# Output rows of nodes without edges: all made in the gathering part of the last stage

## The chip, the cores and the metric

The kernel runs on one core of a Trainium2 chip. Its time is the device time of one launch in microseconds. The engines are TensorE (PE, with its weight loads as PEld), VectorE (DVE), ScalarE (ACT), GpSimd (POOL) and SyncE (SP, which issues most transfers); sixteen DMA engines move the data.

## The reference

Four graph layers follow each other on 100000 nodes of 128 numbers, with 50000 edges that are sorted by their target. Behind each layer stands a residual and a layer norm. The last two layers are what matters here:

```python
x = _layernorm(x + L0(x)); x = _layernorm(x + L1(x))            # layers 0 and 1
# layer 2: one self loop a node, norm = 1/sqrt(deg_src * deg_dst)
h = x @ W2; agg = segment_sum(h[src] * norm[:, None], dst)       # edges and loops
x = _layernorm(x + relu(agg + b2))
# layer 3
h = x @ W3; agg = segment_sum(h[src] * edge_weight[:, None], dst)
y = agg + b3
y = (y - mean(y)) * rsqrt(var(y) + 0.001) * gamma + beta
out = _layernorm(x + relu(y))
```

A node that is no edge's target has `agg = 0` in layer 3, so its `relu(y)` is the same row for all such nodes, the default row. Its output is the layer norm of its own row of x3 (x before layer 3) plus that row. The kernel writes this to all rows of the output, and then overwrites those of the nodes that have edges.

## The kernel before

Nodes are taken in 196 blocks of 512 rows, edges in 98 blocks of 512 (`EB`), each as 4 times 128 rows. The stages run one after the other: a setup, `nodes01`, `edges1`, `nodes23`, `edges2` (the second edge stage, layer 2) and `edges3` (the last stage, layer 3). In a stage each engine has its own program: a list of steps, one a block, in the order in which the code stands, tied to the others by semaphores. No scheduler and no pool decides the order. `t.back(k)` in a step is the block k steps ago (ahead of it, if k is negative), so the lags `TO_...` set which blocks one step works on. `two_loops` runs the steps of the last stage, the middle of its two parts as loops.

**Second edge stage.** For each block POOL gathers 4 x 128 rows of a table by index (`gather`, L191), DVE adds the block's own rows (`t_both`, L1992), PE transposes, DVE scans along the edges, PE multiplies with the weights, DVE and ACT add the residual and norm it, SP stores. The ring of gathered rows has 8 blocks. Beside this, the stage makes the default rows of the first 49 of the 98 pairs of node blocks, one half (a block of 512 rows) a step: SP loads a pair of x3 (512 KB) every other step, DVE copies the half's 512 norm factors and adds the default row in place (`default_half`, L1841 and L1842, at the step's end), ACT scales it with four activations (`default_half_out`, L1853, one step later), SP stores the pair to the output (512 KB).

**Last stage.** It has two parts. In the gathering part (steps 0 to 97) POOL gathers with a ring of 4 blocks: the gather of block t waits until DVE has multiplied block t-4 by its edge weights (`u_weighted`, L2211). DVE, PE and ACT make y of each block, and SP stores it as `y_rows`. Beside this go the default rows of pairs 49 to 97, one half a step, four halves ahead of the step (`EARLY = 4`); SP loads and stores a pair every other step. In the scattering part SP loads y and the residual's rows again; DVE and ACT do both norms of a block (`u_n`, `u_res`, L227), and POOL scatters 4 x 128 rows to the output (`scatter`, L198). This part's steps on DVE and ACT begin at step 92 (`TO_NORM`), so steps 92 to 97 hold work of both parts. POOL's first scatter comes behind its last gather, and ahead of it stands a wait for all stores of default rows (`e == 0` in its program), since both write the same tensor.

SP's order in a step of the last stage: the row of flags for the scan (`u_cont`), the load of a pair of x3, the store of a pair, the store of y, then the loads of the second part.

Of the kernel before, what the change touches and what calls it, by code (L numbers as in the profile page):

```python
# [11 lines left out]
P = 128  # L12
H = 128
G = 4
BLK = G * P
# [9 lines left out]
DMA = 16  # L25
# [20 lines left out]
class Turn:  # L46
# [32 lines left out]
    def live(self, n):  # L79
        return not self.fixed or 0 <= self.b < n  # L80
# [16 lines left out]
def after(eng, sem, count, most=None):  # L97

    if isinstance(count, int):
        count = count if most is None else min(count, most)  # L100
        if count <= 0:
            return
    eng.wait_ge(sem, count)
# [17 lines left out]
def pair_rows_of(table):  # L121

    return table.rearrange("(b p h j) f -> b p h (j f)", p=P, h=2, j=G)
# [1734 lines left out]
def edges2(nc, tab, s, ring, to_edges2, out, NB, EB):  # L1858


    with ExitStack() as ctx:
        def sb(name, shape, dt=F32):
            return ctx.enter_context(nc.sbuf_tensor(name, shape, dt))

        def ps(name):
# [2 lines left out]
        sem = phase_semaphores(nc, ctx, "edges2", sum(to_edges2.values(), []))  # L1868
        RING, UNROLL, FIRST, LOOP_TO = 8, 8, 16, EB // 8 * 8
        TO_SCAN, TO_PRODUCT, TO_GROW, TO_SUM, TO_ROOT, TO_APPLY, TO_STORE = 2, 3, 3, 4, 5, 6, 9  # L1870
        TO_DEFAULT = 1
        STEPS = EB + TO_APPLY

        rows, own, cont, sdeg = ring["rows"], ring["own"], ring["cont"], sb("t_sdeg", [9 * G, 8, P], BF16)
# [2 lines left out]
        od, v, o = sb("t_od", [P, 4, G, H]), sb("t_v", [P, 4, G, H]), sb("t_o", [P, 4, G, H])  # L1877
        st = sb("t_st", [P, 4, G, 3])
        guard, sd, rs, nm = (sb(f"t_{m}", [P, 4, G]) for m in ("guard", "sd", "rs", "nm"))
        x3, default_o, rs3 = sb("t_x3", [P, 4, 2 * G, H]), sb("t_default", [P, 4, 2 * G, H]), sb("t_rs3", [P, 8, G])  # L1880
        bank_s, bank_o = ps("t_ps_s"), ps("t_ps_o")

        rows_in, own_in, cont_in = to_edges2["rows_in"], to_edges2["own_in"], to_edges2["cont_in"]
# [3 lines left out]
         scaled, applied) = (sem(m) for m in (  # L1887
             "added", "turned", "scanned", "picked", "product", "grown", "summed", "counted", "guarded", "rooted",
             "inverted", "scaled", "applied"))
        x3_in, default_saved = [sem(f"x3_in{i}") for i in range(4)], [sem(f"default_saved{i}") for i in range(4)]  # L1890
        defaulted, default_ready = sem("defaulted"), sem("default_ready")
        own_v, o_v = rows_of(tab["t2"][NB * BLK:, :]), rows_of(tab["t3"][NB * BLK:, :])
        x3_v, default_v = pair_rows_of(tab["t3"][0:NB * BLK, :]), pair_rows_of(out[0:(NB - 2) * BLK, :])
        sdeg_v = tab["sdeg"].rearrange("r (b j p) -> b j r p", j=G, p=P)
        block = ctx.enter_context(nc.Block())

        @block.sync
        def _(sp):
            def pair(tile, m):
                return tile[:, m % 4].rearrange("p (h j) f -> p h (j f)", h=2)  # L1900

            for m in range(4):
                sp.dma_start(pair(x3, m), x3_v[m]).then_inc(x3_in[m], DMA)
            for t in range(EB + TO_STORE):
                if t < EB:
                    if t >= 7:
                        after(sp, added, t - 7)
                        after(sp, grown, t - 7)
                        sp.dma_start(own[:, t % 8], own_v[t]).then_inc(own_in[t % 8], DMA)
                        after(sp, scanned, t - 7)  # L1910
                        sp.dma_start(cont[:, t % 8, :],
                                     tab["cont"][:, t * BLK:(t + 1) * BLK].broadcast_to([P, BLK])).then_inc(cont_in[t % 8], DMA)
                    after(sp, product, t - 7)
                    sp.dma_start(sdeg[:, t % 8, :], sdeg_v[t]).then_inc(sdeg_in[t % 8], DMA)
                m = t // 2 + 1
                if t % 2 == 0 and 4 <= m < EB // 2:
                    after(sp, default_ready, 2 * (m - 4) + 2)
                    sp.dma_start(pair(x3, m), x3_v[m]).then_inc(x3_in[m % 4], DMA)
                m = (t - 5) // 2
                if t % 2 == 1 and live(m, EB // 2):  # L1920
                    sp.wait_ge(default_ready, 2 * m + 2)
                    sp.dma_start(default_v[m], pair(default_o, m)).then_inc(default_saved[m % 4], DMA)
                e = t - TO_STORE
                if live(e, EB):
                    sp.wait_ge(applied, e + 1)
                    sp.dma_start(o_v[e], o[:, e % 4]).then_inc(saved[e % 4], DMA)
            for q in range(4):
                sp.wait_ge(saved[q], DMA * len(range(q, EB, 4)))
                sp.wait_ge(default_saved[q], DMA * len(range(q, EB // 2, 4)))

        @block.gpsimd
        def _(pool):
# [24 lines left out]
        @block.scalar  # L1957
        def _(act):
            def step(t):
                e = t.back(TO_ROOT)  # L1960
                if e.live(EB):
                    act.wait_ge(guarded, e.b + 1)
                    after(act, inverted, e.b - 3)
                    nc.scalar.activation(sd[:, e.of(4), :], guard[:, e.of(4), :], ACT.Sqrt).then_inc(rooted, 1)
                e = t.back(TO_GROW)
                if e.live(EB):
                    act.wait_ge(own_in[e.of(8)], landed(8, e))
                    act.wait_ge(picked, e.b + 1)
                    after(act, summed, e.b - 3)
                    for j in range(G):  # L1970
                        i = nc.scalar.activation(od[:, e.of(4), j, :], own[:, e.of(8), j, :], ACT.Copy,
                                                 scale=degs[:, e.of(4), j:j + 1])
                    i.then_inc(grown, 1)
                e = t.back(TO_APPLY)
                if e.live(EB):
                    act.wait_ge(scaled, e.b + 1)
                    if e.past(4):
                        act.wait_ge(saved[e.of(4)], landed(4, e.back(4)))
                    scale_shift(nc, o[:, e.of(4)], v[:, e.of(4)], rs[:, e.of(4), :], nm[:, e.of(4), :]).then_inc(applied, 1)
                u = t.back(TO_DEFAULT)  # L1980
                if u.live(EB):
                    default_half_out(nc, act, default_o, x3, rs3, u, default_saved, defaulted, default_ready, s)
            staggered(act, FIRST, LOOP_TO, STEPS, UNROLL, step)

        @block.vector
        def _(dve):
            def step(t):
# [27 lines left out]
                if e.live(EB):  # L2015
# [11 lines left out]
                    nc.vector.scalar_tensor_tensor(guard[:, e.of(4), :], st[:, e.of(4), :, SQUARES], 1.0 / H,  # L2027
                                                   s["epsdeg"][:, bass.ds(e.b * G, G)],
                                                   ALU.mult, ALU.add).then_inc(guarded, 1)
                if t.live(EB):  # L2030
                    default_half(nc, dve, x3, rs3, t, 0, x3_in, default_ready, defaulted, s)
            staggered(dve, FIRST, LOOP_TO, STEPS, UNROLL, step)


# [16 lines left out]
def edges3(nc, tab, s, out, NB, EB, LAST):  # L2051


    with ExitStack() as ctx:
# [3 lines left out]
        def ps(name):  # L2058
            return [ctx.enter_context(nc.psum_tensor(f"{name}{i}", [P, G, P], F32)) for i in range(4)]

        sem = phase_semaphores(nc, ctx, "edges3")
        RING, UNROLL, FIRST = 4, 8, 16
        TO_SCAN, TO_PRODUCT, TO_COPY = 3, 4, 5
        EARLY = 4
        TO_NORM = EB // 4 * 4 - 4
        TO_SUM, TO_OUT, TO_SCATTER = TO_NORM + 1, TO_NORM + 2, TO_NORM + 5
        FILL_TO, DRAIN, DRAIN_TO = TO_NORM - 4, TO_NORM + 20, (TO_NORM + EB) // 8 * 8 - 8
# [14 lines left out]
            for m in ("own_in", "cont_in", "scattered", "x3_in", "o_saved", "y_saved", "y_in"))  # L2082
# [2 lines left out]
             "weighed", "turned", "scanned", "product", "y_copied", "defaulted", "o_ready", "countedA", "rootedA",  # L2085
             "invertedA", "scaledA", "appliedA", "gained", "moved", "summed", "countedB", "rootedB", "invertedB",
             "scaledB", "appliedB"))
        NP, DONE = NB // 2, EB // 2
        own_v, y_v = rows_of(tab["t3"][NB * BLK:, :]), rows_of(tab["y3"])
        x3_v = pair_rows_of(tab["t3"][0:NB * BLK, :])  # L2090
        o_v = pair_rows_of(out[0:(NB - 2) * BLK, :])
# [4 lines left out]
        def _(sp):  # L2096
# [5 lines left out]
            for t in range(-2, EB + TO_SUM):  # L2102
                if live(t, EB):
                    after(sp, scanned, t - 3)
                    sp.dma_start(cont[:, t % 4, :],
                                 tab["cont"][:, t * BLK:(t + 1) * BLK].broadcast_to([P, BLK])).then_inc(cont_in[t % 4], DMA)
                m = (t + 9) // 2
                if t % 2 == 1 and 4 <= m < NP - DONE:
                    sp.wait_ge(o_ready, 2 * (m - 4) + 2)
                    sp.dma_start(pair(x3, m), x3_v[DONE + m]).then_inc(x3_in[m % 4], DMA)  # L2110
                m = (t + 1) // 2
                if t % 2 == 1 and live(m, NP - DONE):
                    sp.wait_ge(o_ready, 2 * m + 2)
                    if DONE + m == NP - 1:
                        sp.dma_start(o_last, pair(o, m)[0:LAST // (2 * G)]).then_inc(o_saved[m % 4], DMA)
                    else:
                        sp.dma_start(o_v[DONE + m], pair(o, m)).then_inc(o_saved[m % 4], DMA)
# [50 lines left out]
        def _(act):  # L2168
            def step(t, fill, drain):
# [23 lines left out]
                if drain and e.live(EB):  # L2193
# [1 line left out]
                    if e.past(4):  # L2195
                        act.wait_ge(scattered[e.of(4)], landed(4, e.back(4), G))
                    scale_shift(nc, res[:, e.of(4)], v[:, e.of(4)], rsB[:, e.of(2), :], nmB[:, e.of(2), :]).then_inc(appliedB, 1)
                u = t.back(-EARLY)
                if fill and u.live(EB):
                    default_half_out(nc, act, o, x3, rs3, u, o_saved, defaulted, o_ready, s)  # L2200
            for u in range(EARLY):
                default_half_out(nc, act, o, x3, rs3, Turn(u // UNROLL, u % UNROLL, UNROLL), o_saved, defaulted, o_ready, s)
            two_loops(act, FIRST, FILL_TO, DRAIN, DRAIN_TO, STEPS, UNROLL, step)

# [1 line left out]
        def _(dve):  # L2206
            def step(t, fill, drain):
# [22 lines left out]
                if fill and e.live(EB):  # L2230
# [4 lines left out]
                    nc.vector.tensor_tensor_scan(run[:, e.of(4), :], cont[:, e.of(4), :], flat(bank_s[e.of(4)]),  # L2235
                                                 initial=run[:, e.back(1).of(4), BLK - 1:BLK] if e.past(1) else 0.0,
                                                 op0=ALU.mult, op1=ALU.add).then_inc(scanned, 1)
                u = t.back(-EARLY)
                if fill and u.live(EB):
                    default_half(nc, dve, x3, rs3, u, DONE * 2 * G, x3_in, o_ready, defaulted, s)  # L2240
                e = t.back(TO_NORM)
                if drain and e.live(EB):
                    k = e.of(2)
# [7 lines left out]
                if drain and e.live(EB):  # L2251
# [10 lines left out]
                    after(dve, scaledB, e.b - 1)  # L2262
                    after(dve, rootedB, e.b - 1)
                    stats_of(nc, stB[:, k], v[:, e.of(4)]).then_inc(countedB, 1)
            for u in range(EARLY):
                default_half(nc, dve, x3, rs3, Turn(u // UNROLL, u % UNROLL, UNROLL), DONE * 2 * G, x3_in, o_ready, defaulted, s)
            two_loops(dve, FIRST, FILL_TO, DRAIN, DRAIN_TO, STEPS, UNROLL, step)

# [51 lines left out]
```

## Time and profile before

| what | value |
|---|---|
| median of 3 runs | 5339.41 us (5339.17 to 5340.63) |
| profiled execution, its own time | 5351.55 us |
| its span | 5349.8 us |
| second edge stage, first gather to last (392) | 3747.5 to 4260.2 us |
| last stage, gathers (392) | 4286.6 to 4811.8 us |
| last stage, scatters (392) | 4812.1 to 5340.6 us |
| DMA traffic of the whole kernel | 1239.08 MB, mean 232 GB/s |

All times in the rows below count from the start of the span of that one execution. The view by stretches gives the busy time of each engine in a stretch, with the number of its instructions, the granted TensorE clock as a share of full speed, the mean busy share of the DMA engines and what they moved. In a group of instructions, out<-in names the tiles; t_ is the second edge stage, u_ the last; `u_x` is a tile of x3, `u_o` one of finished default rows, `u_res` finished rows of nodes with edges. An idle time is followed by what ended it; "issue" is time in which the engine waited for nothing that the profile shows. Busy time of an engine that is not the bottleneck costs nothing by itself.

### The profile page before, as it was taken

Reading aid. Unit: us, or ns where it says so; the run is one execution under the profiler, and the core shown is the slowest. Engines: PE = TensorE matmul, PEld = TensorE weight load, DVE = VectorE, ACT = ScalarE, POOL = GpSimd, SP = SyncE. Lnnn points to the kernel's source line nnn. Section 1 sums busy time; section 2 is a strip of 40 time slices with the busy share of each in tenths; the row PEclk is TensorE's granted clock in tenths of the full one; section 3 lists DMA queues with packets and bytes.
Section 4 is the critical chain, followed back from the end, with each engine's and each line's share of the span. In section 5 each row is a group of like instructions: output and inputs, shape, how many; then the busy total and the mean of one; then the engine's idle time right before and its main releaser. Section 6 shows DMA issues by size and latency. Waiting matters only on the chain. (4 is left out here: it accounts for less than half of the span.)

```text
span 5349.8 us, 82636 instructions
## 1 busy us (share of the span) xinstructions
PE 4167.1 (78%) x18166; PEld 2591.6 (48%) x18166; DVE 4294.2 (80%) x8844; ACT 3558.1 (67%) x9029; POOL 4032.8 (75%) x4129
## 2 busy tenths in 40 slices
PE   6999999999999879999999888888577745550000
PEld 3555555555555434444444688887355434440000
DVE  7899989899998658888888899999788844457776
ACT  3676676766767536666666688888688843346665
POOL 6778777787877677777776477777777677777777
PEclk9999999999999989999999999999555566765555
DMA  7889888888888548777777799999799866774443
GB/s 191 214 222 228 226 224 226 223 227 226 224 227 224 160 123 244 208 205 206 210 204 205 263 376 380 376 377 363 257 282 284 253 218 215 223 227 149 136 136 102
DMA packets 1057579, 1239.08 MB, mean 232 GB/s; under 512 B 554590, under 2 KB 724120, under 8 KB 1057334
## 3 DMA queue, kind: packets, MB, share of 16 engines
q1 hardware_dynamic: 952406, 1085.72, 64.3%
q0 software_dynamic: 100352, 149.23, 13.2%
q10 hardware_dynamic: 4576, 1.60, 0.1%
q14 instruction: 181, 1.48, 0.1%
q8 instruction: 64, 1.05, 0.1%
HBM read 648.66 MB, written 438.76 MB: 203 GB/s over the span
## 5 line engine op out<-in xcount | busy, mean ns | idle before, releaser
L191 POOL DMA_INDIRECT u_rows<-t_rows,home_cols x392 | 406.0, 1036 | 145.6 <-issue 118.3
L1220 POOL DMA_INDIRECT ring_rows<-t_rows,home_cols x384 | 417.0, 1086 | 119.4 <-issue 88.2
L198 POOL DMA_INDIRECT out<-u_res,scatter_cols x392 | 407.1, 1039 | 121.7 <-issue 118.1
L191 POOL DMA_INDIRECT ring_rows<-t_rows,home_cols x400 | 396.9, 992 | 130.5 <-issue 115.3
L857 ACT ACTIVATE p_s<-p_ps,cols 128x512 f32<-128x512 f32 x588 | 401.6, 683 | 140.0 <-PE p_ps L833 78.8
L735 POOL DMA_INDIRECT home<-edge_row_cols,scatter_cols x392 | 396.5, 1012 | 119.2 <-issue 119.2
L728 POOL DMA_INDIRECT p_xs<-in_x,src_cols x388 | 390.6, 1007 | 123.2 <-issue 116.1
L728 POOL DMA_INDIRECT p_xd<-in_x,dst_cols x388 | 395.6, 1019 | 107.5 <-issue 102.3
L1229 POOL DMA_INDIRECT home_cols<-home,src_cols x376 | 376.2, 1000 | 111.5 <-issue 86.0
L227 ACT ACTIVATE p_o<-p_v,p_nm,p_rs 128x128 f32<-128x128 f32 x784 | 321.7, 482 | 181.8 <-DVE p_nm L972 181.8
L212 DVE BATCH_NORM_STATS2 r_counts<-r_v 128x6 f32<-128x256 f32 x980 | 373.2, 422 | 10.6 <-issue 0.5
L227 ACT ACTIVATE r_x<-r_v,r_nm,r_rs 128x128 f32<-128x128 f32 x784 | 321.7, 482 | 82.6 <-DVE r_nm L1800 82.6
L1853 ACT ACTIVATE u_o<-u_x,cols,u_rs 128x128 f32<-128x128 f32 x392 | 161.0, 482 | 304.6 <-DVE u_x L1842 304.6
L1633 PEld LDWEIGHTS r_ps_n<-r_wn,r_h 128*128 128x128 f32 x2352 | 312.5, 193 | 10.4 <-issue 0.3
L1633 PE MATMUL r_ps_n<-r_wn,r_h 128*128 128x128 f32 x2352 | 312.5, 276 | 0.0
L234 PE MATMUL u_ps_s<-ident,u_weighted 128*128 128x128 f32 x392 | 102.7, 414 | 263.0 <-DVE u_weighted L2211 263.0
L1611 POOL TENSOR_TENSOR r_v<-r_x,default_row 128x512 f32<-128x512 f32 x192 | 244.5, 1274 | 70.8 <-ACT r_x L227 70.8
L2211 DVE TENSOR_TENSOR u_weighted<-u_rows,edge_weight_cols 128x512 f32<-128x512 f32 x98 | 67.3, 686 | 271.6 <-DMA u_rows<-t_rows,home_cols 271.6
L792 PEld LDWEIGHTS p_ps<-w_swapped,p_xT 128*128 128x128 f32 x1568 | 220.7, 201 | 120.4 <-issue 102.0
L918 DVE TENSOR_TENSOR p_r<-p_s,p_r 128x512 f32<-128x512 f32 x392 | 261.4, 667 | 18.3 <-ACT p_s L857 17.7
L869 ACT ACTIVATE p_h<-p_ps,cols 128x512 f32<-128x512 f32 x196 | 134.7, 687 | 210.8 <-PE p_ps L798 210.8
L1314 ACT ACTIVATE q_s<-q_ps,cols 128x512 f32<-128x512 f32 x294 | 202.1, 687 | 84.4 <-PE q_ps L1263 42.3
(306 smaller groups left out, 13954.9 us busy)
## 6 DMA issues: line engine op xcount, KB each, us to landing
ring_rows<-in_x SPq DMA_DIRECT2D x98, 512.0 KB, 6.5
p_xT<-p_xt SPq DMA_DIRECT2D x392, 128.0 KB
t_rows<-p_o SPq DMA_DIRECT2D x98, 512.0 KB
p_x1T<-p_oT SPq DMA_DIRECT2D x392, 128.0 KB
hT<-ring_own SPq DMA_DIRECT2D x98, 512.0 KB
q_hn<-hT SPq DMA_DIRECT2D x98, 512.0 KB, 4.8
r_h<-hT SPq DMA_DIRECT2D x98, 512.0 KB
r_x<-t_rows SPq DMA_DIRECT2D x98, 512.0 KB
```

The costliest lines, as they stand in the source:

```text
L191: nc.gpsimd.indirect_dma_start(out=rows[:, j, :], out_offset=None, in_=table, in_offset=bass.IndirectOffsetOnAxis(ap=idx[:, j:j + 1], axis ...
L198: nc.gpsimd.indirect_dma_start(out=table, out_offset=bass.IndirectOffsetOnAxis(ap=idx[:, j:j + 1], axis=0), in_=rows[:, j, :], in_offset=N ...
L212: i = nc.vector.bn_stats(st[:, j:j + 2, :].rearrange("p j k -> p (j k)"), v[:, j:j + 2, :].rearrange("p j f -> p f j"))
L227: i = nc.scalar.activation(dst[:, j, :], v[:, j, :], ACT.Identity, bias=nm[:, j:j + 1], scale=rs[:, j:j + 1])
L728: nc.gpsimd.indirect_dma_start(out=rows[:, j, :], out_offset=None, in_=a["x"], in_offset=bass.IndirectOffsetOnAxis(ap=idx[:, j:j + 1], axi ...
L735: nc.gpsimd.indirect_dma_start(out=tab["home"], out_offset=bass.IndirectOffsetOnAxis(ap=s["scat"][:, k:k + 1], axis=0), in_=s["at"][:, k:k ...
L857: nc.scalar.activation(act_out[i][:, :], flat(bank_r if i else bank_t), ACT.Silu, bias=col(LS0 + i)).then_inc(r_act[i], 1)
L918: nc.vector.tensor_tensor(hs[i + 1][:, n.of(4 if i == 2 else 2), :], act_out[i][:, :], hs[i][:, n.of(2), :], ALU.add).then_inc(r_added[i], 1)
L1220: nc.gpsimd.indirect_dma_start(out=rows[:, e % 4, j, :], out_offset=None, in_=tab["t1"], in_offset=bass.IndirectOffsetOnAxis(ap=s["home"][ ...
L1229: nc.gpsimd.indirect_dma_start(out=s["home"][:, k:k + 1], out_offset=None, in_=tab["home"], in_offset=bass.IndirectOffsetOnAxis(ap=s["src" ...
L1611: nc.gpsimd.tensor_tensor(v3[:, n % 6], x3[:, n % 4], to4(s["default"]), ALU.add).then_inc(summed3, 1)
L1633: i_mm = nc.tensor.matmul(bank_n[i % 2][:, j, :], h[:, i % 6, tile(j)], wn[:, :], start=False, stop=i > 0 and j == G - 1)
```

## The change

The second edge stage makes no default rows any more: its tiles, semaphores, transfers and instructions for them are gone. The gathering part of the last stage makes all 98 pairs. Each of its steps does a whole pair, both halves behind one another, and runs two pairs ahead (`EARLY = 2`), so the four halves ahead of the first step stay; SP loads and stores a pair in each step. The load of pair t+4 is issued in step t, behind the wait for pair t to be done, and so is the store of pair t.

```diff
@@ edges2 @@
-        TO_DEFAULT = 1
...
-        x3, default_o, rs3 = sb("t_x3", [P, 4, 2 * G, H]), sb("t_default", [P, 4, 2 * G, H]), sb("t_rs3", [P, 8, G])
...
-        x3_v, default_v = pair_rows_of(tab["t3"][0:NB * BLK, :]), pair_rows_of(out[0:(NB - 2) * BLK, :])
...
-            for m in range(4):
-                sp.dma_start(pair(x3, m), x3_v[m]).then_inc(x3_in[m], DMA)
             for t in range(EB + TO_STORE):
...
-                m = t // 2 + 1
-                if t % 2 == 0 and 4 <= m < EB // 2:
-                    after(sp, default_ready, 2 * (m - 4) + 2)
-                    sp.dma_start(pair(x3, m), x3_v[m]).then_inc(x3_in[m % 4], DMA)
-                m = (t - 5) // 2
-                if t % 2 == 1 and live(m, EB // 2):
-                    sp.wait_ge(default_ready, 2 * m + 2)
-                    sp.dma_start(default_v[m], pair(default_o, m)).then_inc(default_saved[m % 4], DMA)
                 e = t - TO_STORE
...
-                u = t.back(TO_DEFAULT)
-                if u.live(EB):
-                    default_half_out(nc, act, default_o, x3, rs3, u, default_saved, defaulted, default_ready, s)
             staggered(act, FIRST, LOOP_TO, STEPS, UNROLL, step)
...
-                if t.live(EB):
-                    default_half(nc, dve, x3, rs3, t, 0, x3_in, default_ready, defaulted, s)
             staggered(dve, FIRST, LOOP_TO, STEPS, UNROLL, step)
@@ edges3 @@
-        EARLY = 4
+        EARLY = 2
...
-        NP, DONE = NB // 2, EB // 2
+        NP, DONE = NB // 2, 0
...
-                m = (t + 9) // 2
-                if t % 2 == 1 and 4 <= m < NP - DONE:
+                m = t + 4
+                if 4 <= m < NP - DONE:
                     sp.wait_ge(o_ready, 2 * (m - 4) + 2)
                     sp.dma_start(pair(x3, m), x3_v[DONE + m]).then_inc(x3_in[m % 4], DMA)
-                m = (t + 1) // 2
-                if t % 2 == 1 and live(m, NP - DONE):
+                m = t
+                if live(m, NP - DONE):
                     sp.wait_ge(o_ready, 2 * m + 2)
...
-                u = t.back(-EARLY)
-                if fill and u.live(EB):
-                    default_half_out(nc, act, o, x3, rs3, u, o_saved, defaulted, o_ready, s)
-            for u in range(EARLY):
+                m = t.back(-EARLY)
+                if fill and m.live(EB):
+                    for u in (m.twice(0), m.twice(1)):
+                        default_half_out(nc, act, o, x3, rs3, u, o_saved, defaulted, o_ready, s)
+            for u in range(2 * EARLY):
                 default_half_out(nc, act, o, x3, rs3, Turn(u // UNROLL, u % UNROLL, UNROLL), o_saved, defaulted, o_ready, s)
...
-                u = t.back(-EARLY)
-                if fill and u.live(EB):
-                    default_half(nc, dve, x3, rs3, u, DONE * 2 * G, x3_in, o_ready, defaulted, s)
+                m = t.back(-EARLY)
+                if fill and m.live(EB):
+                    for u in (m.twice(0), m.twice(1)):
+                        default_half(nc, dve, x3, rs3, u, DONE * 2 * G, x3_in, o_ready, defaulted, s)
...
-            for u in range(EARLY):
+            for u in range(2 * EARLY):
                 default_half(nc, dve, x3, rs3, Turn(u // UNROLL, u % UNROLL, UNROLL), DONE * 2 * G, x3_in, o_ready, defaulted, s)
```

`m.twice(i)` is the half block 2m + i of pair m:

```python
def twice(self, i):
    return Turn(self.q, 2 * self.slot + i, 2 * self.unroll)
```

POOL's and PE's instructions stand in the same order before and after. DVE, in the loop of the gathering part of the last stage, before: one step runs from one `u_weighted` to the next.

```order
L2211 TENSOR_TENSOR u_weighted<-u_rows,edge_weight_cols 128x512
L2235 SCALAR_TENSOR_TENSOR u_run<-u_cont,u_run,u_ps_s 128x512
L1841 COPY u_rs<-rs_cols 128x4
L1842 TENSOR_TENSOR u_x<-u_x,default_row 128x512
L2211 TENSOR_TENSOR u_weighted<-u_rows,edge_weight_cols 128x512
```

The same place on DVE after the change:

```order
L2188 TENSOR_TENSOR u_weighted<-u_rows,edge_weight_cols 128x512
L2212 SCALAR_TENSOR_TENSOR u_run<-u_cont,u_run,u_ps_s 128x512
L1841 COPY u_rs<-rs_cols 128x4
L1842 TENSOR_TENSOR u_x<-u_x,default_row 128x512
L1841 COPY u_rs<-rs_cols 128x4
L1842 TENSOR_TENSOR u_x<-u_x,default_row 128x512
L2188 TENSOR_TENSOR u_weighted<-u_rows,edge_weight_cols 128x512
```

A second copy and addition of the default row stand directly behind the first, ahead of the next block's multiplication.

ACT, in steps 93 and 94 of the last stage (the first `u_res` is in step 94), before: `u_o` are finished default rows, x4 four activations.

```order
L2181 ACTIVATE u_sdA<-u_stA,eps 128x4
L227 ACTIVATE u_n<-u_yi,u_nmA,u_rsA 128x128 x4
L2190 ACTIVATE u_sdB<-u_stB,eps 128x4
L1853 ACTIVATE u_o<-u_x,cols,u_rs 128x128 x4
L2175 ACTIVATE u_yo<-u_ps_o 128x512
L2181 ACTIVATE u_sdA<-u_stA,eps 128x4
L227 ACTIVATE u_n<-u_yi,u_nmA,u_rsA 128x128 x4
L2190 ACTIVATE u_sdB<-u_stB,eps 128x4
L227 ACTIVATE u_res<-u_v,u_nmB,u_rsB 128x128 x4
L2175 ACTIVATE u_yo<-u_ps_o 128x512
```

And after:

```order
L2157 ACTIVATE u_sdA<-u_stA,eps 128x4
L227 ACTIVATE u_n<-u_yi,u_nmA,u_rsA 128x128 x4
L2166 ACTIVATE u_sdB<-u_stB,eps 128x4
L1853 ACTIVATE u_o<-u_x,cols,u_rs 128x128 x8
L2151 ACTIVATE u_yo<-u_ps_o 128x512
L2157 ACTIVATE u_sdA<-u_stA,eps 128x4
L227 ACTIVATE u_n<-u_yi,u_nmA,u_rsA 128x128 x4
L2166 ACTIVATE u_sdB<-u_stB,eps 128x4
L227 ACTIVATE u_res<-u_v,u_nmB,u_rsB 128x128 x4
L1853 ACTIVATE u_o<-u_x,cols,u_rs 128x128 x8
L2151 ACTIVATE u_yo<-u_ps_o 128x512
```

Before, step 93 has the last four activations of default rows; after, steps 93, 94 and 95 have eight each, and those of step 95 stand behind the second `u_res`.

SP, at the last store of default rows (the one of 84 partitions), before:

```order
L2105 DMA u_cont<-cont_row 128x512
L2115 DMA out<-u_o 84x1024
L2121 DMA y_rows<-u_yo 128x512
L2126 DMA u_yi<-y_rows 128x512
L2130 DMA u_own<-t_rows 128x512
L2105 DMA u_cont<-cont_row 128x512
L2121 DMA y_rows<-u_yo 128x512
L2126 DMA u_yi<-y_rows 128x512
L2130 DMA u_own<-t_rows 128x512
L2105 DMA u_cont<-cont_row 128x512
```

And after:

```order
L2081 DMA u_cont<-cont_row 128x512
L2093 DMA out<-u_o 128x1024
L2097 DMA y_rows<-u_yo 128x512
L2102 DMA u_yi<-y_rows 128x512
L2106 DMA u_own<-t_rows 128x512
L2081 DMA u_cont<-cont_row 128x512
L2091 DMA out<-u_o 84x1024
L2097 DMA y_rows<-u_yo 128x512
L2102 DMA u_yi<-y_rows 128x512
L2106 DMA u_own<-t_rows 128x512
L2097 DMA y_rows<-u_yo 128x512
```

The last store, which stood in the last but two of the steps that load flags, now stands in the last of them, and there is one in each step.

## Rows read from the trace of the kernel before

**Rows 1.** The page, busy time and share of an engine.

```profile
PE 4167.1 (78%) x18166; PEld 2591.6 (48%) x18166; DVE 4294.2 (80%) x8844; ACT 3558.1 (67%) x9029; POOL 4032.8 (75%) x4129
```

**Rows 2.** Stretches: us, PE, PEld, DVE, ACT, POOL busy, PEclk, DMA share, GB/s.

```profile
3300.00:3700.00 400.00, 344.28 (x2761) 322.64 (x2759) 388.72 (x991) 346.72 (x1407) 303.64 (x365) 1.00 1.01 377
3863.00:4255.00 392.00, 283.68 (x996) 198.53 (x994) 332.90 (x844) 343.92 (x996) 299.31 (x305) 0.50 0.91 282
...
4286.60:4811.80 525.20, 268.48 (x1221) 228.87 (x1221) 249.78 (x419) 214.16 (x509) 405.97 (x392) 0.68 0.70 222
4812.10:5340.60 528.50, 13.80 (x53) 11.10 (x53) 386.13 (x1052) 353.96 (x961) 407.06 (x392) 0.50 0.41 133
```

**Rows 3.** POOL's groups in the three stretches: busy, mean ns | idle before <-releasers.

```profile
L191 POOL DMA_INDIRECT ring_rows<-t_rows,home_cols x392 | 389.3, 993 | 124.1 <-issue 113.2 <-DVE t_both L1992 6.4 <-POOLq L37 4.4
...
L191 POOL DMA_INDIRECT u_rows<-t_rows,home_cols x392 | 406.0, 1036 | 145.6 <-issue 118.3 <-POOLq L37 26.4 <-DVE u_weighted L2211 0.9
...
L198 POOL DMA_INDIRECT out<-u_res,scatter_cols x392 | 407.1, 1039 | 121.7 <-issue 118.1 <-ACT u_res L227 3.7
```

**Rows 4.** Timeline, gathering part of the last stage: start, us, engine, line.

```profile
4606.96 0.69 DVE L2211 TENSOR_TENSOR u_weighted<-u_rows,edge_weight_cols 128x512 f32<-128x512 f32 x1 [5.80 <-DMA u_rows<-t_rows,home_cols]
4607.30 1.18 POOL L191 DMA_INDIRECT u_rows<-t_rows,home_cols  x1 [0.30 <-issue]
...
4608.78 0.95 POOL L191 DMA_INDIRECT u_rows<-t_rows,home_cols  x1 [0.30 <-issue]
4608.81 0.69 DVE L1842 TENSOR_TENSOR u_x<-u_x,default_row 128x512 f32<-128x512 f32 x1
...
4611.27 0.68 DVE L1842 TENSOR_TENSOR u_x<-u_x,default_row 128x512 f32<-128x512 f32 x1
4611.29 1.49 POOL L191 DMA_INDIRECT u_rows<-t_rows,home_cols  x1 [0.30 <-issue]
```

**Rows 5.** Timeline at the start of the last stage, four additions in a row.

```profile
4289.90 0.69 DVE L1842 TENSOR_TENSOR u_x<-u_x,default_row 128x512 f32<-128x512 f32 x1
4290.39 1.02 POOL L191 DMA_INDIRECT u_rows<-t_rows,home_cols  x1 [0.31 <-issue]
...
4290.57 0.69 DVE L1842 TENSOR_TENSOR u_x<-u_x,default_row 128x512 f32<-128x512 f32 x1
...
4291.25 0.69 DVE L1842 TENSOR_TENSOR u_x<-u_x,default_row 128x512 f32<-128x512 f32 x1
4291.71 1.04 POOL L191 DMA_INDIRECT u_rows<-t_rows,home_cols  x1 [0.30 <-issue]
```

**Rows 6.** DMA issues: count, KB each, median us from issue to landing.

```profile
u_x<-t_rows SPq DMA_DIRECT2D x49, 512.0 KB, 6.0
...
out<-u_o SPq DMA_DIRECT2D x48, 512.0 KB, 6.8
```

**Rows 7.** Timeline, from the last default rows to the first scatter.

```profile
4795.03 1.63 ACT L1853 ACTIVATE u_o<-u_x,cols,u_rs 128x128 f32<-128x128 f32 x4
...
4796.57 0.57 ACT L2175 ACTIVATE u_yo<-u_ps_o 128x512 f32<-128x512 f32 x1
...
4803.81 0.42 SPq L2115 DMA_DIRECT2D out<-u_o  x1
...
4806.57 0.30 ACT L2190 ACTIVATE u_sdB<-u_stB,eps 128x4 f32<-128x4 f32 x1 [1.20 <-DVE u_stB L212]
...
4812.09 1.02 POOL L198 DMA_INDIRECT out<-u_res,scatter_cols  x1 [0.31 <-issue]
...
4812.52 0.30 ACT L2190 ACTIVATE u_sdB<-u_stB,eps 128x4 f32<-128x4 f32 x1 [1.20 <-DVE u_stB L212]
...
4814.26 0.57 ACT L2175 ACTIVATE u_yo<-u_ps_o 128x512 f32<-128x512 f32 x1
```

**Rows 8.** Timeline of ACT inside the scattering part, one block to the next.

```profile
5000.56 0.28 ACT L2181 ACTIVATE u_sdA<-u_stA,eps 128x4 f32<-128x4 f32 x1
...
5005.88 0.28 ACT L2181 ACTIVATE u_sdA<-u_stA,eps 128x4 f32<-128x4 f32 x1
```

More of the change, by code:

```diff
@@ L1889, in edges2 @@
              "inverted", "scaled", "applied"))
-        x3_in, default_saved = [sem(f"x3_in{i}") for i in range(4)], [sem(f"default_saved{i}") for i in range(4)]
-        defaulted, default_ready = sem("defaulted"), sem("default_ready")
         own_v, o_v = rows_of(tab["t2"][NB * BLK:, :]), rows_of(tab["t3"][NB * BLK:, :])
-        x3_v, default_v = pair_rows_of(tab["t3"][0:NB * BLK, :]), pair_rows_of(out[0:(NB - 2) * BLK, :])
         sdeg_v = tab["sdeg"].rearrange("r (b j p) -> b j r p", j=G, p=P)
@@ L1898, in _ @@
         def _(sp):
-            def pair(tile, m):
-                return tile[:, m % 4].rearrange("p (h j) f -> p h (j f)", h=2)
-            for m in range(4):
-                sp.dma_start(pair(x3, m), x3_v[m]).then_inc(x3_in[m], DMA)
             for t in range(EB + TO_STORE):
@@ L1928, in _ @@
                 sp.wait_ge(saved[q], DMA * len(range(q, EB, 4)))
-                sp.wait_ge(default_saved[q], DMA * len(range(q, EB // 2, 4)))
         @block.gpsimd
```

## The prediction

> **What bounds the kernel now.** I read the page's list of engines first: POOL is busy three quarters of the span [rows 1]. That is an average over stages, so I went to the view by stretches and to the groups of POOL's instructions next. The reader is to see that in both stages that the change touches POOL issues without rest. In the second edge stage its 392 gathers take 389.3 us and are idle 124.1, of which 113.2 is the 0.3 us between any two of them, and only 6.4 is a wait for DVE. In the gathering part of the last stage the 392 gathers take 406.0 and are idle 145.6, of which 118.3 is that same pause and 26.4 the gap at the change of stage. The 392 scatters take 407.1, with 118.1 of pause and only 3.7 of waiting for ACT [rows 3]. So these three stretches go at POOL's pace, and what costs time there is what lengthens a gather or stops POOL between two of them.
>
> The transfers are the second limit. The DMA engines are busy 0.91 of the second edge stage at 282 GB/s, and 0.70 of the gathering part at 222 GB/s; in a node stage they reach 377 GB/s at a share of 1.01, and that is the most seen here [rows 2].
>
> What lengthens a gather shows in the timeline. One that nothing disturbs takes 0.95 us. The one at 4607.30, begun while the multiplication of the gathered rows (L2211, until 4607.65) was running, took 1.18. The one at 4611.29, begun 0.02 us after an addition of the default row (L1842), took 1.49; the one at 4608.78, begun 0.03 us ahead of such an addition, took 0.95 [rows 4]. So a gather that begins within one of these two VectorE operations, both with two inputs from SBUF, stands until about its end (at most some 0.55 us), and one that has begun is left alone. Against 0.95 us the gathers lose 392 x 0.043 = 16.9 us in the second edge stage and 392 x 0.086 = 33.7 us in the gathering part [rows 3]. Each of the two stages has two such operations a step.
>
> The Trainium skill bears on this: "SBUF — State Buffer", section "Who interferes with whom", says that a VectorE instruction with two SBUF inputs contends with GpSimd instructions that read SBUF, and that the loser blocks fully. The same list infers that a tensor_tensor leaves descriptor generation alone, since that needs the write side. By that inference the moved additions would cost the gathers nothing, both gather terms below would be 0, and the sum +12 as it happens also; the 1.18 and 1.49 us speak against it.
>
> **The change part by part.** *Second edge stage.* It loses 98 copies and 98 additions on DVE, 392 activations on ACT, 49 loads and 49 stores of 512 KB and SP's waits for them. POOL's order is as before. DVE, ACT and the transfers were beside POOL's work, so of their time nothing comes back by itself; what can come back is the lengthening of gathers. One of two operations that hold them is gone: half of 16.9, -8 us. Bounds: 0, if the other one (t_both) does all the holding, and -17 -6 = -23, if it was the additions alone and the 6.4 us of waiting for t_both went with the lighter transfers. I take the middle. At the end of the stage, in the gap of 26.4 us, the last block's chain loses one addition and one group of four activations (0.7 and 1.5 us, as in [rows 4, 7]): -2, between -3 and 0.
>
> *Gathering part, holds.* Each step gets a second copy and addition on DVE, directly behind the first, and ACT 8 activations in place of 4. DVE has room: 249.8 us busy of 525.2 [rows 2], and 98 x 0.69 = 68 more. The third operation a step would in proportion add half of 33.7, +17. But the two additions stand back to back. At the start of the stage, where four do, the gathers that began among them took 1.02 and 1.04: each got in between two additions, though the next one began at once [rows 5]. A second addition then catches a gather only if one begins within it, and one that the first has held is already through. Bounds -17 (the steps fall so that gathers begin ahead of the additions, as the one at 4608.78) to +17; I take half of the upper end, +8.
>
> *Gathering part, transfers.* A step moved 222 GB/s x 525.2/98 us = 1.19 MB, and gets one more half block loaded and stored, 0.52 MB: 1.71 MB. At 377 GB/s that is 4.5 us of the 5.36 us step, so I cost it at nothing; its cover is 0.8 us a step. If that cover goes (at the second edge stage's 282 GB/s, 6.1 us) it is a rival. The load of a pair is issued some two steps (10.7 us) ahead of its use, before the change about five, against a median of 6.0 to 6.8 us for 512 KB transfers here [rows 6]: late only if landing grows by more than half.
>
> *Change from gathers to scatters.* The first scatter has to come behind the last store of default rows, since POOL waits for all of these. Before, this cost nothing: the last store was issued at 4803.81, and POOL went from its last gather to the first scatter at 4812.09 with the usual pause [rows 7]. ACT was done with default rows in step 93. Now it has them up to step 95. In steps 92 and 93 it does a group of four more (1.54 us from start to start, 4795.03 to 4796.57), in 94 and 95 two groups: 2 x 1.54 + 2 x 3.08 = 9.24 us, and with 0.7 of DVE ahead of them some 10 us. ACT's step 95 ended at 4814.26 (the copy behind it begins then; such steps take 4812.52 - 4806.57 = 5.95 us, with little idle in them) [rows 7], so the last group ends near 4824.3. With 0.4 to issue and 6.8 until landed [rows 6] the first scatter can go at 4831.5: POOL stands 19.4 us, where it stood 0.3. Queued behind it on POOL are all scatters, and ACT stands for them after four blocks of u_res. Not all of that is lost: the scatters take 528.5 us for 98 blocks, while the settled loop goes 5.32 a block [rows 2, 8], 521.4 in all, so 7.1 us were lost in the mixed steps at the start, when POOL was ahead of ACT. After the stand four blocks lie ready, and I give back 5 of these. Term: +14. Bounds: 0, if POOL catches up wholly (4 x 1.25 = 5.0 a block undisturbed against 5.32), and 22, if nothing is given back and the last landing is slower.
>
> Sum: -8 -2 +8 +14 = +12 us. The profiled execution took 5351.55 us and would take 5363.6. It lies 12 above the median of the three runs, 5339.41, so on that scale the forecast is 5351.
>
> **Rivals.**
> *Transfers set the pace of the gathering part.* For it: 1.71 MB a step asks 319 GB/s, more than the 282 of the second edge stage, whose engines are already busy 0.91 with much the same mix; loads are issued later before use. Against it: the added bytes come in large pieces, and share for share (0.70 of 5.36 us, and 0.52 MB at 377 GB/s, 1.39 us) it is 5.1 us. It decides from 5.36 us a step on. At 5.75, the middle of 5.4 and 6.1, it costs 98 x 0.39 = 38; with -8 -2 +14 and the holds hidden under the transfers, about +42, some 5382.
> *The holds vanish.* If the additions were what held the gathers in the second edge stage, and the pair of them falls between gathers in the last: -17 -2 -17 +14 = -22, 5317. For it: 4608.78 and the start of the stage. Against it: the multiplication L2211 alone holds too (1.18), and DVE's times drift against POOL's, so that pairs will not fall well in all 98 steps.
> *The late start is hidden.* Scatters start later, but POOL, with four blocks ready, catches up with ACT and DVE: -8 -2 +8 +0 = -2, 5337. For it: undisturbed scatters need 5.0 to 5.1 of 5.32 us. Against it: POOL waited only 3.7 us for u_res in the whole stretch, so it was hardly waiting for anybody [rows 3], and has little to catch up with.
>
> **How the numbers follow.** Forecast 0.50, its own range 5338 to 5365; transfers 0.17; holds vanish 0.17; hidden 0.16. A measurement of this kernel tells 0.2% from no change, 10.7 us: slower begins at 5350, faster below 5329. Slower: transfers, and somewhat over half of the forecast, 0.46. Faster: the vanishing holds and a little, 0.18. The same: the rest, 0.36. The range reaches from 5322, which leaves out half of the second rival, to 5395, which leaves out the dear end of the first.
>
> **What would show it.** Gathers of the second edge stage at a mean near 970 ns (now 993), those of the last stage near 1055 (now 1036). DMA share near 0.95 in the gathering part, with the stretch from first to last gather not over 535 us. The last store of default rows issued near 4824 on the old scale, and POOL idle some 19 us before the first scatter, released by a landing of that store; scatters then in about 523 us. It is wrong if the gathers wait for the rows' multiplication or for loaded pairs (transfers), if the means of gathers fall in both stages, or if the scatters become quicker by as much as they start late.

## The result and the profile after

The changed kernel takes 5349.62 us (median of 16 runs, 5343.02 to 5357.71), the kernel before 5338.83 (16 runs, 5325.96 to 5346.35). The ratio is 1.0021, with an interval from 1.0013 to 1.0029: slower by some 11 us (7 to 15 by the interval), where 5351 had been forecast. The profiled execution took 5351.06 us, half a microsecond less than the profiled one of before; that one, as the forecast noted, lay 12 above its median, and the experiments show in which stretch.

By stretches (columns as in [rows 2]): the second edge stage, the gathers and the scatters of the last stage.

```profile
3863.00:4255.00 392.00, 279.51 (x1001) 196.93 (x1001) 276.50 (x692) 228.94 (x693) 296.96 (x307) 0.51 0.64 180
4279.30:4795.40 516.10, 288.73 (x1189) 230.30 (x1212) 314.95 (x603) 355.72 (x878) 396.88 (x392) 0.60 0.94 323
4812.00:5340.10 528.10, 9.98 (x39) 8.45 (x40) 379.71 (x1037) 349.64 (x950) 408.90 (x392) 0.50 0.41 131
```

The transfers moved from one stage to the other: share 0.91 to 0.64, and 0.70 to 0.94. POOL's groups, as in [rows 3]:

```profile
L191 POOL DMA_INDIRECT ring_rows<-t_rows,home_cols x392 | 382.2, 975 | 124.1 <-issue 119.3 <-POOLq L37 4.4 <-DVE t_both L1970 0.3
L191 POOL DMA_INDIRECT u_rows<-t_rows,home_cols x392 | 397.0, 1013 | 145.2 <-issue 118.9 <-POOLq L37 25.9 <-DVE u_weighted L2188 0.3
L198 POOL DMA_INDIRECT out<-u_res,scatter_cols x392 | 408.9, 1043 | 135.7 <-issue 116.2 <-DMA out<-u_o 16.5 <-ACT u_res L227 2.7
```

The second edge stage's gathers went from 993 to 975 ns. Their idle time is 124.1 us as before: the 6.4 us that [rows 3] put down to `t_both` were 21 of the usual pauses of 0.3 us, so nothing came back there. No gather waits for data. New is the third line's 16.5 us: POOL waits for the last store of default rows. The timeline there, to be held against [rows 7]:

```profile
4794.37 1.08 POOL L191 DMA_INDIRECT u_rows<-t_rows,home_cols  x1 [0.30 <-issue]
...
4795.81 3.17 ACT L1853 ACTIVATE u_o<-u_x,cols,u_rs 128x128 f32<-128x128 f32 x8
...
4804.69 3.17 ACT L1853 ACTIVATE u_o<-u_x,cols,u_rs 128x128 f32<-128x128 f32 x8
...
4807.88 0.36 SPq L2091 DMA_DIRECT2D out<-u_o  x1
...
4811.99 1.28 POOL L198 DMA_INDIRECT out<-u_res,scatter_cols  x1 [16.54 <-DMA out<-u_o]
...
4812.02 1.63 ACT L227 ACTIVATE u_res<-u_v,u_nmB,u_rsB 128x128 f32<-128x128 f32 x4
```

Two steps of ACT with eight more activations each lie 8.9 us apart, where such steps took 5.95 before. The last group ends some 12.4 us behind POOL's last gather, and the store takes another 4.1. The last line is the third block's `u_res`, done at 4813.7, after POOL has begun to scatter.

In the gathering part, two steps of the changed kernel (to [rows 4]):

```profile
4560.63 0.68 DVE L1842 TENSOR_TENSOR u_x<-u_x,default_row 128x512 f32<-128x512 f32 x1
4560.66 1.48 POOL L191 DMA_INDIRECT u_rows<-t_rows,home_cols  x1 [0.30 <-issue]
...
4561.31 0.68 DVE L1842 TENSOR_TENSOR u_x<-u_x,default_row 128x512 f32<-128x512 f32 x1
...
4565.98 0.69 DVE L1842 TENSOR_TENSOR u_x<-u_x,default_row 128x512 f32<-128x512 f32 x1
...
4566.21 1.28 POOL L191 DMA_INDIRECT u_rows<-t_rows,home_cols  x1 [0.31 <-issue]
...
4566.65 0.69 DVE L1842 TENSOR_TENSOR u_x<-u_x,default_row 128x512 f32<-128x512 f32 x1
```

In each of these two steps one gather is held, by the first of the two additions, and its wait ends as the second begins. Counted over the 96 steps of the stretch with such a pair, 31 gathers are held (over 1.0 us) by a first addition and one by a second; 45 more are held by the multiplication `u_weighted`.

### The profile page after: what moved, and what is told of

Same layout as the page of the kernel before. It is cut to its first block and busy times, and to the rows that moved or that the text cites. A ratio compares the mean times of both kernels' runs of the same rounds, so it can differ in the third digit from the quotient of the medians.

```text
span 5349.3 us, 82552 instructions
## 1 busy us (share of the span) xinstructions
PE 4169.4 (78%) x18043; PEld 2587.2 (48%) x18166; DVE 4292.0 (80%) x8844; ACT 3561.3 (67%) x9029; POOL 4018.5 (75%) x4129
## 5 line engine op out<-in xcount | busy, mean ns | idle before, releaser
L191 POOL DMA_INDIRECT u_rows<-t_rows,home_cols x392 | 397.0, 1013 | 145.2 <-issue 118.9
L1853 ACT ACTIVATE u_o<-u_x,cols,u_rs 128x128 f32<-128x128 f32 x784 | 312.0, 480 | 158.8 <-DVE u_x L1842 158.8
L762 POOL TENSOR_TENSOR p_rs<-p_guard,minus_half 128x12 f32<-128x12 f32 (+2 forms) x101 | 227.5, 2252 | 38.4 <-DVE p_guard L1012 30.8
```

The costliest lines, as they stand in the source:

```text
L191: nc.gpsimd.indirect_dma_start(out=rows[:, j, :], out_offset=None, in_=table, in_offset=bass.IndirectOffsetOnAxis(ap=idx[:, j:j + 1], axis ...
L1853: i = nc.scalar.activation(o[:, m.of(4), k, :], x3[:, m.of(4), k, :], ACT.Identity, bias=s["cols"][:, 15:16], scale=rs3[:, u.of(8), j:j + 1])
```

## The experiments

**The kernel before, four traces more.** No edit.

> The kernel before, unchanged, profiled once more. Theory (the traced execution of before was a slow one, 12 us above its median, because its gathers in the last stage happened to fall on the default-row additions): this execution takes 5335 to 5345 us, and its 392 gathers of the last stage span about 514 to 518 us where the first trace has 525.2; second edge stage 512 to 514, scatters 528. Rival (the 12 us lay in the early stages, setup to nodes23): the last stage's gathers span 525 again and the stages before 3747 are shorter.

> The kernel before, unchanged, a third trace. Theory (the last stage's gathers of before have more than one rhythm, one near 507 us and one near 525, and which one an execution falls into decides its time): the span of these gathers is one of the two, or part of the stage goes by each, and the time of the execution follows it: 5331 with 507, 5350 with 525. Rival (the spread of times lies in other stages): the span of the gathers and the time do not go together.

> The kernel before, a fourth trace, for the rhythm of its gathers in the last stage: so far 525, 507 and 507 us. If the slow rhythm is what makes some executions slow, it shows 507 with about 5331 to 5336, or 525 with about 5350.

> The kernel before, a fifth trace, for the same: 507 us of gathers in the last stage with 5331 to 5336 in all, or 525 with about 5350.

Measured: 5331.04, 5333.67, 5337.23 and 5328.03 us, with 507.1, 507.1, 513.8 and 508.2 us from the first to the last gather of the last stage. The second edge stage lies at 512 to 514 and the scatters at 528 to 529 in all. POOL's gathers of the last stage in the first and the third:

```profile
L191 POOL DMA_INDIRECT u_rows<-t_rows,home_cols x392 | 387.9, 990 | 145.6 <-issue 117.6 <-POOLq L37 26.4 <-DVE u_weighted L2211 1.2
```

```profile
L191 POOL DMA_INDIRECT u_rows<-t_rows,home_cols x392 | 394.7, 1007 | 145.6 <-issue 117.9 <-POOLq L37 26.4 <-DVE u_weighted L2211 0.9
```

So the 1036 ns of [rows 3] were one execution's luck: the same operations and gathers fell on each other more often. In all 14 traces of this case the stretch is some 492 us plus what its 392 gathers take beyond 0.95 us each. The additions and multiplications held gathers for 32 us in the first trace, and for 13 to 20 in these four. The first expectation (514 to 518 us) was too high. There are not two rhythms, as the second supposed, since 513.8 lies between, and the stages ahead differ by some us as well.

**Each half of the change alone.** The first takes the new second edge stage and the old last one, the second the reverse.

```diff
 # only2
 edges2: no x3, default_o, rs3, their transfers and steps
 edges3: EARLY = 4; NP, DONE = NB // 2, EB // 2        (as before)
 # only3
 edges2: as before
 edges3: EARLY = 2; NP, DONE = NB // 2, 0              (as changed)
```

> The second edge stage without default rows as in the changed kernel, the last stage as before (so the output rows of the first 49 pairs of blocks without edges are left out). Theory (one of two holding operations gone): gathers of the second edge stage at a mean of 975 ns as in the changed kernel, the stage 7 us shorter, no stand at the first scatter; 5331 us, ratio 0.9985. Rival (the lighter second edge stage gives nothing, its gathers are held by the other addition anyway): 5339, ratio 1.000.

> The second edge stage as before, the last stage as changed (the first 49 pairs are made twice). Theory (the change costs by the stand of POOL ahead of the first scatter, about 16.5 us, and little else): 5339 + 16.5 + 2 = 5357, ratio 1.0034; POOL waits 15 to 19 us for the last store of default rows, gathers of the last stage span 514 to 520. Rival (the third addition a step holds the gathers): the same total, but the gathers of the last stage span 8 to 17 us more than in an ordinary execution of the kernel before, and the stand is hidden in the scatters, which span less than 528.

Measured: 0.9980 [0.9969, 0.9991], and 1.0043 [1.0029, 1.0057]; multiplied, they give the change's 1.0021 within their intervals. In the first the second edge stage's gathers took 969 ns, and 503.2 us from first to last. The second, gathers and scatters of the last stage:

```profile
L198 POOL DMA_INDIRECT out<-u_res,scatter_cols x392 | 408.8, 1043 | 135.8 <-issue 118.3 <-DMA out<-u_o 16.6 <-DMA out<-u_res,scatter_cols 0.6
L191 POOL DMA_INDIRECT u_rows<-t_rows,home_cols x392 | 396.7, 1012 | 145.6 <-issue 118.8 <-POOLq L37 26.4 <-DVE u_weighted L2212 0.3
```

The same wait, and 515.9 us of gathers in the last stage against 506.8 in the first: the loss is in the last stage, and both theory and rival had a part of it, the stand 16 and the gathers some 9 in this pair.

**The changed kernel without its last four pairs.**

```diff
-                if fill and m.live(EB):
+                if fill and m.live(EB - 4):
... (the same on DVE, in SP's loads and stores, and in POOL's wait)
```

> The changed kernel without the last four pairs of default rows (they are left out of the output), so that default rows end in step 91 in place of 95. Theory (the stand is the whole loss): no wait of POOL ahead of the first scatter, the time falls by 16.5 us against the changed kernel, to about 5333, ratio to before 0.9988. Rival (scatters end when DVE and ACT end, the stand only hides that): the wait goes, but the scatters span 10 or more us longer, and the ratio stays near 1.002.

Measured: 0.9989 [0.9979, 0.9999], 0.32% below the changed kernel's ratio (each known to about 0.1%), and no stand:

```profile
4792.20 0.95 POOL L191 DMA_INDIRECT u_rows<-t_rows,home_cols  x1 [0.30 <-issue]
4793.45 1.09 POOL L198 DMA_INDIRECT out<-u_res,scatter_cols  x1 [0.30 <-issue]
```

The gathers took 515.9 us and the scatters 529.7: the rival falls, and the stand is worth about 15 to 17, though the times alone, with these intervals, would allow 10 to 24.

**Default rows six pairs ahead; default row in PSUM; both.**

```diff
 # early6
-        EARLY = 2
+        EARLY = 6          # x3 in 8 buffers; pair t+12 loaded and pair t+4 stored in step t
 # psum_row
-    nc.vector.tensor_tensor(x3[...], x3[...], to4(s["default"]), ALU.add)
+    nc.vector.tensor_tensor(x3[...], to4(s["row"]), x3[...], ALU.add)    # row: PSUM
... (PE's transposes have two PSUM banks in place of four)
```

> The changed kernel, but with default rows six pairs ahead of the step in place of two (eight buffers of x3, twelve halves ahead of the first step, loads and stores of pairs four steps earlier), so that they end in step 91. Theory (the stand ahead of the first scatter is a price of where the default rows end): POOL goes from the last gather to the first scatter in 0.3 us, gathers of the last stage span 514 to 519 as in the changed kernel; 5333, ratio 0.999. Rival (a longer start: eight more halves on DVE and ACT and four more loads ahead of the first step hold the first gathers or the first y): gathers span 525 or more, ratio 1.001.

> The changed kernel with the default row of the last stage held in PSUM (the transposes' banks go from four to two for it), so that the addition has one input from SBUF and one from PSUM, with the same time on DVE. Theory (a gather that begins within an operation with two inputs from SBUF stands until its end): no gather is lengthened at an addition of the default row any more, only at the multiplication; lengthening 24 us to about 12, gathers of the last stage span 503 to 508 in place of 516; ratio 1.000. Rival (what holds gathers is the addition's writing, or the transfers at a DMA share of 0.94): they span 514 to 518, ratio 1.002.

> Both: default rows six pairs ahead, default row in PSUM. Theory (the two costs are apart and add up): 5350 - 16 - 11 = 5323, ratio 0.9967, faster than both kernels. Rival (the time that the gathers win is lost again to waiting for the mixed steps of DVE and ACT): no stand and short gathers, but scatters that wait for finished rows and span 535 or more, ratio 0.999.

Measured: 0.9998 [0.9989, 1.0007], 1.0000 [0.9988, 1.0012] and 0.9975 [0.9966, 0.9984]. The first has no stand and 512.8 us of gathers, a little under the 514 to 519 expected; the last has no stand, 505.6 us of gathers, and scatters that do not wait longer (529.5 us). It beats both kernels. The second keeps a stand of 18.0 and has 506.7 us of gathers; its timeline:

```profile
4506.34 0.69 DVE L1842 TENSOR_TENSOR u_x<-u_ps_d,u_x 128x512 f32<-128x512 f32 x1
4506.45 0.95 POOL L191 DMA_INDIRECT u_rows<-t_rows,home_cols  x1 [0.30 <-issue]
...
4510.15 0.69 DVE L2191 TENSOR_TENSOR u_weighted<-u_rows,edge_weight_cols 128x512 f32<-128x512 f32 x1 [2.47 <-DMA u_rows<-t_rows,home_cols]
4510.22 1.45 POOL L191 DMA_INDIRECT u_rows<-t_rows,home_cols  x1 [0.30 <-issue]
```

Begun 0.11 us into the addition the gather takes 0.95; begun 0.07 into the multiplication, both of whose inputs are in SBUF, 1.45. Of all 95 gathers that begin within an addition here none takes over 0.96 us, where 33 of 91 took over 1.0 in the changed kernel. The second SBUF input is what holds. Two banks in place of four for the transposes are no rival for this: the first kernel of the next group has them too, with the default row in SBUF, and there 35 of 89 are held.

**Why nothing is given back after the stand.** The first is the changed kernel with gamma and beta in PSUM and without the residual, so that no operation of the scattering part on a whole block has two inputs from SBUF; the second is the fastest kernel with gamma and beta in PSUM too.

```diff
 # drain_free (on the changed kernel; g3 and be3 rows in PSUM in both)
-  nc.vector.scalar_tensor_tensor(v[...], n[:, k], 0.0, own[...], ALU.max, ALU.add)
+  nc.vector.scalar_tensor_tensor(v[...], to4(s["be3_row"]), 0.0, n[:, k], ALU.max, ALU.add)
 # rows3_psum (on early6_psum)
-  nc.vector.tensor_tensor(n[:, k], n[:, k], to4(s["g3"]), ALU.mult)      # be3 likewise
+  nc.vector.tensor_tensor(n[:, k], to4(s["g3_row"]), n[:, k], ALU.mult)
... (in both, PE's transposes have two PSUM banks in place of four)
```

> The changed kernel, with the stand as it is, but in the scattering part no VectorE operation on a block has two inputs from SBUF any more: the rows gamma and beta stand in PSUM, and the residual is left out of the output (the beta row is added in its place); the transposes' banks go from four to two. Theory (after the stand POOL does not catch up because each block one scatter is held by these operations, which ties POOL to the pace of DVE and ACT, 5.4 us a block): scatters at a mean of 985 ns in place of 1043, POOL goes at 5.15 us a block until the 16 us are used up, then waits for finished blocks; first to last scatter 515 to 522 in place of 528; 5338 to 5343, ratio 1.000. Rival (a scatter's own pace at this traffic is what POOL has): mean 1030 or more, first to last scatter 527 to 530.

> As the fastest so far (default rows six pairs ahead, default row in PSUM), with gamma and beta in PSUM as well; the residual stays an input from SBUF. Theory (DVE and ACT set the pace of the scattering part, POOL is only tied to them): scatters 15 to 20 ns shorter in the mean, but first to last scatter 526 to 530 as before; ratio 0.9975. Rival (the scatters' lengthening is the pace): first to last scatter 518 to 523, ratio 0.996.

Measured: 1.0005 [0.9995, 1.0014], with this group of scatters, 519.6 us from first to last:

```profile
L198 POOL DMA_INDIRECT out<-u_res,scatter_cols x392 | 385.3, 983 | 151.6 <-issue 128.0 <-DMA out<-u_o 17.3 <-ACT u_res L227 6.3
```

and 0.9964 [0.9951, 0.9976], with 529.6 us and scatters 10 ns shorter than the fastest kernel's 1041, less than the 15 to 20 expected:

```profile
L198 POOL DMA_INDIRECT out<-u_res,scatter_cols x392 | 404.2, 1031 | 125.7 <-issue 120.0 <-ACT u_res L227 5.7
```

In the middle of the stretch (block 60) the scatter began behind the end of the block's `u_res` by 7.7 us in the changed kernel, by 2.4 in the kernel before, by 1.0 in the first of these; right after the stand it was 16.1 us in the changed kernel and in the first of these. So without holds POOL catches up fully, with them it stops one block short of where it ran before (5.3 of 5.4 us). And shorter scatters do nothing for the stretch when POOL is not behind: DVE and ACT set its pace. Even then the stand is not all given back: 519.6 us of scatters are 9 less than in the kernel before, against a stand of 17.3, since the first blocks of `u_res` come late themselves. Whether the last kernel beats 0.9975 these runs don't tell.

## Why the prediction was right

The terms, from the spans of all traces that hold the same code of a stage (mean; the difference is after less before):

| term | forecast | measured | from |
|---|---|---|---|
| gathers, second edge stage | -8 | -8.2 | 512.4 (6 traces), 504.1 (8) |
| gap between the stages | -2 | -0.5 | 26.4, 25.9 |
| gathers, last stage | +8 | +4.6 | 511.4 (6: 506.8 to 525.2), 516.0 (3: 515.9 to 516.2) |
| stand | +19 | +16.2 | 0.3, 16.5 |
| given back in the scatters | -5 | -0.6 | 528.7 (6), 528.1 (2) |
| sum | +12 | +11.5 | medians: +10.8 |

The direction and the largest term, the stand, came as forecast, by the mechanism that was forecast. That the sum fits to 0.5 us is in part luck: the holds and the stand were forecast 3.4 and 2.8 us too dear, the gap and what is given back 1.5 and 4.4 too good. The measured +4.6 also leans on one slow trace of before: without it that stretch's mean is 508.6, the term +7.4 and the sum +14.3.

- *Second edge stage.* One of two holding operations gone, half of the lengthening: right. The 6.4 us that the forecast read as a wait, and took into its lower bound, were no wait (above). The gap lost less than thought; the half that left its last step was, it seems, hardly on its chain.
- *Holds.* Right that a second addition catches next to nothing: 0.1 us of lengthening in the changed kernel, and as much with the last stage alone changed. The stretch lost more to holds all the same, 24 us in the three traces with this code against 15 to 22 in the four later ones of before, and not where the forecast had put its +8. In the changed kernel the multiplication holds gathers for 11 us, against 1 to 5 before, and the additions for 10, against 12 to 15; with the last stage alone changed it is 5 and 17. Why gathers fall more often on the one or the other is open, so that the size came near is luck. The forecast's 1055 ns, moreover, stood on 1036 of an execution that was slow just there; it was 1013 against 990 in most of the ordinary ones, +9 us by these, +4.6 by the mean over all six. The profile was of an execution 12 us above the median, and the forecast moved the sum over to the median without asking in which stretch those 12 us lay: this one alone was 13.8 above its mean (525.2 less 511.4), so they were in a term of the sum.
- *Where the default rows end.* The last group behind the last gather: 12.5 us forecast (4824.3 less 4811.8), 12.4 measured. Issue and landing 7.2 forecast, 4.1 measured: the 6.8 was the median of 512 KB stores in a busy stage; this one has 336 KB (84 of 128 partitions) and goes when the gathers have ended. Which of the two made it quicker is not shown.
- *Given back.* This step failed. The 5.32 us a block in [rows 8] is the commonest period, but before the change, too, about every eighth block takes 5.7 and two more 5.4; the mean over the stretch is 5.39, and of the 7.1 us only some 2.3 were lost in the first ten blocks. POOL did gain 8.4 of its 16.1 us on `u_res`, but it had no four blocks in stock: `u_res` itself came late in steps of 8.9 us, and the third was done at 4813.7. The 3.7 us that [rows 3] put down to `u_res` were 12 of the usual pauses of 0.3 us, no wait.
- *The rivals.* Transfers: refuted, no gather waits for data at a share of 0.94, though loads and stores of pairs land later (medians 6.7 and 7.9 us, before 6.0 and 6.8). Holds vanish: refuted, the second edge stage kept over half of its lengthening (993 to 975 ns, against 950) and the last stage lost none. Late start hidden: refuted by 528.1 us of scatters.

Open is what decides how many gathers of an execution begin within such operations; five traces of before showed 507 to 525 us with the same instructions.

On the Trainium skill's page "SBUF — State Buffer", section "Who interferes with whom": its rule on two SBUF inputs is borne out for a gather that begins within such an operation (1.45 against 0.95 us with one input in PSUM), its inference that a tensor_tensor leaves descriptor generation alone is not, for these indirect transfers.

## What to carry to other kernels

Work that must be done before another engine may begin is priced by when it ends, not by how well it hides: here some 9 us more of ACT in four steps (the forecast's estimate) and the last store behind them stopped POOL for 16. A VectorE operation of 0.69 us with two SBUF inputs held a gather on GpSimd by up to 0.54 us [rows 4]; a small operand moved to PSUM took that away here. Before a sum is moved from the profiled execution to the median, find the stretch in which the two differ, by a second trace.

## What the runs showed of the hardware

In these runs an engine that is a little faster than another was tied to it without any semaphore: POOL needs 5.15 us for a block's scatters where nothing holds it, DVE and ACT mostly 5.32. In the timeline of the changed kernel, well inside the scatters:

```profile
5001.65 0.69 DVE L2238 SCALAR_TENSOR_TENSOR u_v<-u_n,u_own 128x512 f32<-128x512 f32 x1
...
5006.97 0.69 DVE L2238 SCALAR_TENSOR_TENSOR u_v<-u_n,u_own 128x512 f32<-128x512 f32 x1
```

```profile
5000.76 0.98 POOL L198 DMA_INDIRECT out<-u_res,scatter_cols  x1 [0.30 <-issue]
5002.05 1.15 POOL L198 DMA_INDIRECT out<-u_res,scatter_cols  x1 [0.30 <-issue]
...
5007.37 1.15 POOL L198 DMA_INDIRECT out<-u_res,scatter_cols  x1 [0.30 <-issue]
```

In each of these blocks (84 of 98 in all) one scatter begins within `u_v`, whose inputs are both in SBUF, stands until its end and takes 1.15 us for 0.98: the next block's is 5.32 us later, as `u_v` is, though a finished block lies ready. In the first 100 us behind the stand the changed kernel scatters 73 times, the one without such operations 78 times:

```profile
4812.00:4912.00 100.00, 77.99 (x73) 0.50 0.47 148
```

```profile
4807.00:4907.00 100.00, 76.51 (x78) 0.53 0.47 153
```

The hold goes one way here. In the changed kernel's gathering part 173 additions begin while a gather runs and take 0.68 us on average, the 21 others 0.69. A gather that has begun is nearly always left alone, as the forecast read from one line: of 321 that began up to 0.04 us ahead of an addition or multiplication with two SBUF inputs, in all traces, 314 took their usual time and seven 1.54 to 1.57 us.
